# Extra identity products on TensorE ahead of its waits, in a chain of attention and expert layers on one core

### What does this kernel compute?

```python
x = x + _L0_xattn_ref(_layernorm(x), ctx, ctx, ...)   # 16 heads of 8: the first "narrow" attention
x = x + _L0_ffn_ref(_layernorm(x), ...)               # 8 experts, top 2, F=512
x = x + _L1_xattn_ref(_layernorm(x), ctx, ...)        # 16 heads of 128, then a gated MLP (mlp1)
x = x + _L1_ffn_ref(_layernorm(x), ...)               # 16 experts, top 2, F=256 (ffn1)
x = x + _L2_xattn_ref(_layernorm(x), ctx, ctx, ...)   # narrow again, 12 of 128 keys pruned per head
x = x + _L2_ffn_ref(_layernorm(x), ...)               # 8 gated experts, top 2, F=512 (ffn2)
x = x + _L3_xattn_ref(_layernorm(x), ctx, ...)        # similarity attention, 4 feature products
x = x + _L3_ffn_ref(_layernorm(x), ...)               # one expert, F=512, then a norm (ffn3)
```

### What was edited?

A new helper issues products of the 128x128 identity with itself. Their result goes to a PSUM bank that is free at that place and nothing reads it. Calls stand ahead of waits: in turns 0 to 5 of both narrow attentions, in the last values of the attentions, at the entries and ends of stages. In `turn` the wait for the copy of the turn before now stands ahead of the products. The last stage but one has its `transpose_tiles` written out as two halves, with products around each.

```diff
+            def keep_busy(at, products):
+                for _ in range(products):
+                    mm(bank[at][:, 0:P], ident[:, :], ident[:, :])
...
                 def turn(it, n):
-                    pe.wait_ge(exps_done[prune], 8 * (n + 1))
                     if n == 0:
                         pe.wait_ge(queries_ready, 2 * prune + 2)
+                    elif prune:
+                        pe.wait_ge(second_copied[prune], n)
                     else:
+                        pe.wait_ge(first_copied[prune], n)
+                    if n < 6:
+                        keep_busy(7 if prune else 6, ((5, 2, 1, 1, 1, 1), (4, 3, 1, 1, 0, 0))[prune][n])
+                    pe.wait_ge(exps_done[prune], 8 * (n + 1))
+                    if prune and n > 0:
                         pe.wait_ge(first_copied[prune], n)
...
# values, last unit of the first attention
+                    if n == UNITS - 1:
+                        keep_busy(0, 4)
# turn_kept and values_kept, last unit of the pruned attention, each
+                    if n == UNITS - 1:
+                        keep_busy(3, 4)
# ffn: hidden, ahead of its wait for h_ready (gated, first)
+                            if not begun:
+                                keep_busy(6, 5)
# ffn: output, ahead of its wait for h_ready
+                    if f.E == 1:
+                        keep_busy(6 + half if f.gated else 7, 4 + 5 * (half and f.gated))
# mixed (ffn1, ffn2): hidden(0) and hidden(1)
                     if s == 1:
+                        if not f.gated:
+                            keep_busy(6, 8)
                         transpose_half(1, source, f.entry_bank(1))
+                    if s < 2:
+                        keep_busy(0 if f.gated and s == 0 else 6, ((16, 7), (3, 9))[f.gated][s])
...
             narrow_attention(False)
+            keep_busy(0, 5)
             attention_output(False, w("wo0"), 1, 5)
+            keep_busy(0, 14)
             transpose_half(0, xn, 4)
             transpose_half(0, att, 6)
             transpose_half(1, xn, 7)
+            keep_busy(0, 9)
             ffn(ffn0, b2_0, None, w("r0"))
...
             project_tok(w("wv2"), ctxT, 4)
+            keep_busy(7, 6)
             transpose_tiles(xn)
             pe.wait_ge(feat_ready, 1)
             pe.sem_inc(feat_ready, -1)
             project(w("wq2"), xnT, 6, (0,))
+            keep_busy(7, 9)
             narrow_attention(True)
...
             mixed(ffn2, None, xn, w("r2"))
-            transpose_tiles(xn)
+            keep_busy(5, 16)
+            transpose_half(0, xn, 0)
+            keep_busy(5, 2)
+            transpose_half(1, xn, 1)
+            keep_busy(5, 6)
             pe.wait_ge(feat_ready, 1)
...
             for g in range(2):
+                keep_busy(6, 2)
                 pe.wait_ge(x3_prob, 1)
...
             m.then_inc(x3_hc, 1)
+            keep_busy(3, 9)
             pe.wait_ge(x3_feats, 1)
             pe.sem_inc(x3_feats, -1)
             project_features(4, [1, 2, 3])
+            keep_busy(3, 12)
             pe.wait_ge(y_free, 2)
             pe.sem_inc(y_free, -2)
             ffn(ffn3, None, xn)
```

### Where does the old version spend its time?

One profiled execution on the slowest core, in us unless ns is written; L12 is line 12 of the kernel. 1 busy time (PEld: TensorE's weight loads), 2 busy tenths in 40 slices (PEclk: granted clock), 3 DMA queues, 4 the chain that ended last, 5 costly groups with the idle time before them and its releaser, 6 DMA issues. The chain is left out here.

```text
span 819.8 us, 14606 instructions
## 1 busy us (share of the span) xinstructions
PE 719.1 (88%) x4942; PEld 584.4 (71%) x4942; DVE 517.8 (63%) x1415; ACT 439.8 (54%) x1344; POOL 373.7 (46%) x375
## 2 busy tenths in 40 slices
PE   6986799999899999897679999788879999996775
PEld 3654699998688887775558788556658888884754
DVE  5797774445676666575646677758765566566554
ACT  3893334444577776563124777489734466653221
POOL 6663312112576644433112677485441488864001
PEclk9599799999999999998959999979989999998669
DMA  7000011110000000000003445000010322200000
GB/s 277 2 2 26 14 27 52 40 49 14 1 2 2 2 8 2 1 1 0 7 21 97 145 141 177 16 2 2 3 48 26 103 97 90 78 14 1 0 1 26
DMA packets 14277, 33.13 MB, mean 40 GB/s; under 512 B 1744, under 2 KB 5864, under 8 KB 13952
## 3 DMA queue, kind: packets, MB, share of 16 engines
q1 hardware_dynamic: 14208, 32.26, 12.0%
HBM read 31.63 MB, written 0.62 MB: 39 GB/s over the span
## 5 line engine op out<-in xcount | busy, mean ns | idle before, releaser
L1233 PE MATMUL banks<-input_hi,weights_in_lo 128*128 128x512 f32 x296 | 123.9, 418 | 18.4 <-PEq L1617 11.9
L1233 PE MATMUL banks<-input_lo,weights_in_hi 128*128 128x512 f32 x296 | 118.9, 402 | 0.0
L1233 PE MATMUL banks<-input_hi,weights_in_hi 128*128 128x512 f32 x296 | 118.6, 401 | 0.0
L1233 PEld LDWEIGHTS banks<-weights_out,hidden 128*128 128x128 f32 x864 | 105.6, 200 | 11.1 <-issue 8.1
L1233 PE MATMUL banks<-weights_out,hidden 128*128 128x128 f32 x864 | 106.9, 284 | 7.0 <-PEq L1561 6.3
L992 ACT ACTIVATE probabilities<-banks,neg_max 128x128 f32<-128x128 f32 x256 | 92.3, 479 | 17.5 <-DVE neg_max L1945 17.5
L1095 ACT ACTIVATE hidden<-banks,cols 128x512 f32<-128x512 f32 x80 | 54.1, 689 | 75.5 <-ACTq L1093 75.1
L703 POOL TENSOR_TENSOR rstd<-var_eps,neg_half 128x4 f32<-128x4 f32 x24 | 24.9, 1038 | 136.1 <-POOLq L702 115.2
L1233 PEld LDWEIGHTS banks<-input_hi,weights_in_lo 128*128 128x128 f32 x296 | 57.5, 194 | 32.4 <-issue 17.3
L992 ACT ACTIVATION_READ_ACCUMULATOR probabilities<-banks,neg_max 128x1 f32 x256 | 72.9, 319 | 0.0
L813 POOL TENSOR_TENSOR hidden<-hidden,scratch 128x512 f32<-128x512 f32 x48 | 62.0, 1291 | 19.4 <-ACT hidden L1114 16.8
(11 more groups left out here) (277 smaller groups left out, 1734.3 us busy)
## 6 DMA issues: line engine op xcount, KB each, us to landing
scratch<-cw_rows SPq DMA_DIRECT2D x19, 512.0 KB, 3.9
weights_out<-w_in SPq DMA_DIRECT2D x17, 256.0 KB, 2.8
weights_in<-w_in SPq DMA_DIRECT2D x8, 512.0 KB, 3.6
weights_in<-w_in SPq DMA_DIRECT2D x9, 256.0 KB, 3.0
weights_in<-w_in SPq DMA_DIRECT2D x16, 128.0 KB, 2.2
weights_out<-w_in SPq DMA_DIRECT2D x16, 128.0 KB, 2.1
wq<-w1q_in SPq DMA_DIRECT2D x1, 1024.0 KB, 4.9
wo<-w1o_in SPq DMA_DIRECT2D x1, 1024.0 KB, 7.0
```

The lines of the kernel that those rows point to most:

```text
L1233: return pe.matmul(o, l, rh, start=start, stop=stop, **kw)
```

### How fast was the old version?

| | |
|---|---|
| median of 3 runs | 816.88 us (815.95 to 818.89) |
| the profiled execution | 821.47 us, span 819.8 us |
| mean granted TensorE clock | 0.927 of full |
| busy share | PE 88%, PEld 71%, VectorE 63%, ScalarE 54%, GpSimd 46% |
| `[128x512]` split products, three lines | 123.9 + 118.9 + 118.6 us, 401 to 418 ns each |
| `weights_out,hidden` products | 106.9 us, 284 ns each |

### Faster or slower?

The kernel now needs 1.7% less time.

The kernel with the identity products takes 803.44 us (median of 4 runs, 802.79 to 804.67) against 816.79 us before (4 runs, 815.95 to 818.89): a ratio of 0.9826, 95% interval 0.9803 to 0.985, or 13.4 us less. The forecast was 801 us with a range of 793 to 811.

A forecast was written before the change was run, and what follows sets the result against it. The prediction took TensorE as busiest over most of the kernel, slowed by half clock for about 120 us. Gains of 6.5, 3, 3, 2.5, 1 and 3 us sum to 19, less 3 gives 16: 801 us, range 793 to 811.

The forecast's parts named there:

- a sum of 19 us: Whole kernel: gains of 6.5, 3, 3, 2.5, 1 and 3 us added, before 3 us came off.
- the MLP: Behind 400 us: some 18 us of half-clock time is TensorE work, much without a wait between; gain about 6.5 us.
- the first expert block's entry: At 80 us, where 10 us ran at half clock: gain about 2.5 us.
- the first attention: Start of the kernel, 17 us at half clock at 20 us: ScalarE and VectorE set the pace, gain only 1 us.
- the second attention: One of three places with smaller clock falls, counted as gaining 3 us together.
- The price of the products: All calls: one identity product costs 0.24 us at full clock; most fill longer gaps, few lie on the path.
- the strongest way to the other side: Clock still falls in most places; some 150 products cost 0.49 us each ahead of ready transposes: about 824 us; slower, chance 0.03.
- The last two stages: Behind 760 and 780 us: about 9 and 8 us of half-clock work, much on the path; gain 3 us each.
- the transposes before 760 us: Just before 760 us: one of the smaller clock falls, sharing a gain of 3 us together.
- the smaller falls: Second attention, its end and the transposes before 760 us: gain 3 us together.
- The 3 us taken off the sum: Whole kernel: 3 us deducted for products that overrun their gap, run at half clock or don't hold the clock, leaving 16 us.

### Why was the prediction right?

The prediction said: TensorE spends some 120 us at half clock around stage entries and attention starts, the added identity products keep it from falling there, and of a sum of 19 us about 16 come out, 801 us. Measured were 803.4 us, 13.4 us less than before. The mechanism was right; one of its terms rested on a wrong reading, and one counted a gain at a place where the change adds a wait.

**The cause.** The gain is the clock's. With the waits moved as in the change but no products issued, the kernel took 817.5 us against 817.4 before. With the products the time at half clock went from about 120 to 40 us, and 13.4 us of the run with it. The mean clock of every run tells the two kernels apart: 0.923 to 0.937 in 54 runs of the kernel before, 0.974 to 0.977 in the four of the change. Transposes of the identity in place of the products did it equally (802.9 and 803.4 us). And within one program the time follows the clock: without the nine turn products of the second attention, two runs took 798.1 and 798.6 us at a mean clock of 0.982 and 0.981, two others 803.8 and 805.7 us at 0.973.

**The total was closer than its terms.** It missed by 2.4 us. The terms of the MLP and of the first expert block's entry were too large, the first attention's was too small, and in the second attention, counted as a gain, the turn products by the medians cost about 2 us. These errors partly cancel, and that is luck.

**The price of the products.** The prediction took 0.24 us each and said that most fill a wait. The 16 ahead of the 16-expert block took 3.74 us of a gap of 5.5 us. With every count doubled the mean clock rose to 0.991, but the time to 812.0 us: the products then delay what waits behind them. With every count halved it was 806.5 us. So the strongest way to the other side, products that stand in front of work that is ready, is real. In the change it is clearest in the second attention. Ahead of the first expert block and in the similarity attention nine products each also ran partly at half clock, 3.20 and 2.97 us with no wait left behind them; what that costs was not measured apart. The 824 us that the prediction gave for this way don't follow from its terms: 150 products of 0.49 us are 74 us, it put only 7 of them on the path, and it gave no reason for that share.

**Behind 400 us** the prediction claimed 6.5 us, because TensorE was busy there at half clock without a wait between. The products of the gated MLP and the 16-expert block alone gave 4.9 us, 812.5 against 817.4. The term was somewhat large.

**The last two stages** were to give 6 us, and the transposes before 760 us a share of another 3. All products of these stages alone, with those at the transposes, gave 5.8 us, 810.7 against 816.5. The 6 us were about right or slightly large. (By the busy shares of the rows the work at half clock there comes to 9.7 and 9.1 us, not the 9 and 8 that the prediction used.)

**The first expert block's entry** was to give 2.5 us; taking its products out of the variant with the second attention's idle gap filled (798.8 us) cost 2.0 us by the medians and 0.9 by the ratios. The term was somewhat large.

**The first attention** was to give 1 us, since "97 activations" had been done in 20 us at clock 0.57 and 96 in the next 20 at 1.00, so ScalarE and VectorE were said to set the pace. (These are instructions of ScalarE; about half of them read out a sum.) That reading was wrong. Alone, this attention's products gave 2.1 us (3.0 by the ratio), and taking them out of that same variant cost 4.0 us (2.8 by the ratios). Equal counts hid two different limits. In both windows of before ScalarE waited for maxima that VectorE takes from scores; its waits from 20 to 40 and from 40 to 60 us were:

```profile
ACT probabilities L992 <- DVE neg_max L1945: 2.8, 2, 2.3
```

```profile
ACT probabilities L992 <- DVE neg_max L1945: 2.6, 3, 1.6
```

But in the slow window VectorE itself stood waiting for scores from TensorE, 2.2 us, and in the fast one it never did; there it was itself the busiest engine, 18.23 of 20 us. With the clock held, ScalarE worked all of the first 20 us, 117 instructions. Comparing the slow window with the same program steps at full clock, not with the next window, would have shown it.

**The second attention** was counted with the smaller falls, 3 us together. Here the change adds a wait. TensorE idled 2.31 us ahead of unit 2's scores, the clock fell, and four products meant to hold it took 2.08 us at half clock ahead of transposes. ScalarE, the busiest engine there, then waited for transposes 2.4 us in two waits, the longer 1.8 us, and had no such wait before the change. Leaving that attention's nine turn products out gave 801.4 us, though the intervals overlap. What all products of this attention together give or cost was not measured. Leaving them out and putting 8 products into the gap of 2.31 us instead held the clock and gave 798.8 us. The 3 us taken off the sum for products that run at half clock themselves or don't hold it were right in kind; their size was a guess, and it can't be checked apart from the terms.

**What stays open.** Code that is the same up to there was at half clock in the first attention for 17, 10 and 7 us in three profiled executions, so the parts are known to about 1 us only, and the terms of single stages need not add up exactly. What precisely decides when the clock falls was not determined.

### What carries over to other kernels?

Where TensorE is on the path and the granted clock drops behind its waits, work that nobody reads, put into the wait itself, pays: 193 products of 0.24 us gave 13.4 us here, and 215 of them, some moved into the gaps, 21.8 us. Put it where TensorE stands idle before the fall, not at the next convenient call, and give it less time than the gap has: doubled counts gave only 4.5 us, and products behind a gap ran at half clock in front of real work. Judge such a change by medians over several runs, since the length of the low stretches differs between executions, and look at the mean clock of each run beside its time.

### What did the runs show of the hardware?

- Transposes of the identity kept the clock up as well as fp32 products of nearly the same duration: mean clock 0.975 over 802.9 us with either. The Trainium skill, page TensorE: Matmul & The Clock Gate, Part 4 on the PE-mode transpose, says that a transpose doesn't count as busy in the same way and that the full clock doesn't engage for it; the measurement on float32 differs, and decides here.
- The same code was at half clock for 17, 10 and 7 us in three profiled executions. Where the low stretch varies, so does the time of one program: from 798.1 us at mean clock 0.982 to 805.7 us at 0.973 with the second attention's gap open; with it filled, 798.3 to 799.1 us at 0.982 to 0.986.
- A gap of 2.31 us, behind a stretch of small products of 32 rows, was followed by a fall of the clock; with 2.05 us of it filled there was none.
